# Routed two-layer block: the first layer's weights of a tile brought by a transfer on SyncE's queue instead of a ScalarE copy

**Profiler page.** How to read it: one execution, slowest core, us unless ns; L and a number is a source line. 1 busy time by engine, 2 the same in 40 slices (tenths; PEclk the granted TensorE clock), 3 DMA queues, 4 the chain that set the end, 5 groups by cost and what they waited for, 6 DMA issues and landing times.

```text
span 1291.7 us, 41267 instructions
## 1 busy us (share of the span) xinstructions
PE 1234.7 (96%) x12456; PEld 1102.4 (85%) x12456; DVE 1136.6 (88%) x4481; ACT 1093.5 (85%) x3283; POOL 925.5 (72%) x1495
## 2 busy tenths in 40 slices
PE   7989999999999999999999999999999998889982
PEld 6878888888888888888898888988888888768871
DVE  5999999999999999999999999999999894588873
ACT  5989999999999999999999999999999882778871
POOL 4567777777777777777777777777777663367766
PEclk8999999999999999999999999999999996899996
DMA  5000000000000000000000000000000002523320
GB/s 227 6 10 18 17 16 16 16 16 16 16 16 16 16 16 16 16 16 16 16 16 15 16 14 15 15 16 16 16 16 13 15 15 71 161 84 101 97 81 17
DMA packets 39240, 43.09 MB, mean 33 GB/s; under 512 B 4802, under 2 KB 35398, under 8 KB 38800
## 3 DMA queue, kind: packets, MB, share of 16 engines
q1 hardware_dynamic: 33536, 29.43, 7.4%
q0 software_dynamic: 5648, 13.00, 2.7%
HBM read 25.16 MB, written 18.16 MB: 34 GB/s over the span
## 4 chain that ended last, share of the span: by engine, by line
PE 84%; issue 5%; DVE 4%; POOL 3%; ACT 2%; DMA 0%; another core or an unknown queue 0%; ACTq 0%; POOLq 0%; DVEq 0%
PE psZU L774 17%; PE psS L697 14%; PE psZU L789 14%; PE psP L741 9%; PE psZU L777 7%; PE psT L711 5%; PE psT L712 4%; PE psT L713 4%; PE psT L330 2%; PE psS L310 2%; POOL out L538 2%; PE psP L676 1%; PE psM L820 1%; PE psM L811 1%; PE psT L687 1%
## 5 line engine op out<-in xcount | busy, mean ns | idle before, releaser
L1293 POOL TENSOR_TENSOR softmax<-softmax,rinv 128x256 f32<-128x256 f32 (+1 forms) x512 | 413.8, 830 | 220.4 <-DVE rinv L1027 219.6
L865 ACT ACTIVATE softmax<-softmax,nmax 128x128 f32<-128x128 f32 (+1 forms) x1024 | 454.3, 452 | 17.0 <-DVE nmax L1003 16.7
L1003 DVE CUSTOM_DVE_ANT_0 softmax<-psS,mask 128x128 f32<-128x128 f32 (+1 forms) x1024 | 321.6, 352 | 9.2 <-PE psS L697 1.9
L1012 DVE TENSOR_TENSOR p_both<-psP,p_both 128x768 fp32r<-128x768 f32 x256 | 243.7, 952 | 3.6 <-ACT p_both L829 3.6
L829 ACT ACTIVATE t_hi<-psT 128x512 fp32r<-128x512 f32 x256 | 153.0, 598 | 82.7 <-PE psT L713 79.0
L829 ACT ACTIVATE p_both<-psP 128x768 fp32r<-128x768 f32 x256 | 206.5, 807 | 7.7 <-PE psP L741 7.7
L991 DVE TENSOR_TENSOR t_lo<-psT,t_hi 128x512 fp32r<-128x512 f32 x256 | 175.6, 686 | 37.4 <-ACT t_hi L829 37.3
L865 ACT ACTIVATION_READ_ACCUMULATOR softmax<-softmax,nmax 128x1 f32 x1024 | 200.4, 196 | 0.0
L1032 DVE TENSOR_TENSOR z_lo<-psZU,z_hi 128x512 fp32r<-128x512 f32 x256 | 175.3, 685 | 26.1 <-ACT z_hi L829 24.3
L697 PE MATMUL psS<-t_hi,t_lo 64*128 64x128 f32 (+1 forms) x1024 | 165.4, 318 | 1.7 <-DVE nmax L1003 1.7
L774 PE MATMUL psZU<-p_both,xk_hi 128*128 128x512 f32 x512 | 162.1, 398 | 0.0
(11 more groups left out here) (212 smaller groups left out, 3215.2 us busy)
## 6 DMA issues: line engine op xcount, KB each, us to landing
softmax<-routed_rows SPq DMA_DIRECT2D x39, 260.0 KB, 2.7
routed_rows<-padr SPq DMA_DIRECT2D x8, 520.0 KB, 5.0
wx<-ffn_w SPq DMA_DIRECT2D x2, 2058.0 KB, 12.9
xin<-x SPq DMA_DIRECT2D x32, 128.0 KB, 2.1
xres<-x SPq DMA_DIRECT2D x32, 128.0 KB, 2.0
out<-wq_s,ids POOLq DMA_INDIRECT x78
wup_s<-wup SPq DMA_DIRECT2D x1, 1024.0 KB, 5.0
routed_rows<-pay,dst POOLq DMA_INDIRECT x64
```

The costliest lines, as they stand in the source:

```text
L865: last = nc.scalar.activation(prob[:, pb, h, a:z], nscore[:, (s - lag) % 2, h, a:z], ACT.Exp, bias=nmax[:, pb, h, q:q + 1], scale=-1.0, ac ...
L1003: last = v.tensor_tensor_reduce(nscore[:, n1, h, a:z], psS[:, h, a:z], mask[:, a:z], -1.0, -MASKED, ALU.add, ALU.min, nmax[:, p1, h, q:q + 1])
L1012: v.tensor_tensor(by_half(p_lo, s % 2), psPh, by_half(p_hi, s % 2).bitcast(F32), ALU.subtract).then_inc(S["p_split"], 1)
L1293: last = g.tensor_tensor(pr, pr, rinv[:, p2, :, q:q + 1].broadcast_to([P, 2, z - a]), ALU.mult)
```

**Starting point.**

- median of 3 runs: 1282.72 us (1281.11 to 1283.78)
- profiled execution, its own time: 1293.47 us
- its span: 1291.7 us
- busy over the span: PE, DVE, ACT, POOL: 96%, 88%, 85%, 72%
- granted clock of TensorE, mean: 0.975
- rows of a tile, 260 KB, 39 loads on SyncE's queue: 2.7 us from issue to landing (median)
- padding, 520 KB, 8 stores on SyncE's queue: 5.0 us
- `wup`, 1024 KB, 1 load on SyncE's queue: 5.0 us

**Reference program.**

```python
def _attn(x, w_kv_down, w_kv_up, w_q, w_out):      # 32 blocks of 256 tokens, 16 heads of 64, causal
    kv = (x @ w_kv_down) @ w_kv_up
    ...
    att = softmax(where(causal, q @ k.T * scale, -inf))
    return (att @ v) @ w_out

def _ffn(x, centroids, gamma, beta, W1, b1, W2, b2):   # 8192 tokens of width 128, 8 experts, 512 hidden
    expert = argmax(x @ centroids.T)
    alpha = sigmoid(sum(x * centroids[expert]))
    y = x + relu((layernorm(x) * gamma[e] + beta[e]) @ W1[e].T + b1[e]) @ W2[e].T + b2[e]   # e = expert
    return alpha * y + (1 - alpha) * x

x = x + layernorm(_attn(layernorm(x), ...))
x = x + layernorm(_ffn(layernorm(x), ...))
```

**Patch.** The copy of an expert's two-part first-layer weights from `w1` to `w1st` (128 partitions of 4096 bytes, 512 KB) is no longer a ScalarE instruction but a transfer from SBUF to SBUF, issued by SyncE directly behind the load of the same tile's rows. SyncE now waits for the buffer (`h_done`) and, for tile 0, for the end of the weights' split and of the attention's use of the memory. Each of the two buffers has a semaphore of its own on which TensorE waits.

```diff
--- before.py
+++ after.py
@@ -214,11 +214,12 @@
         gmv = sb("gmv", [P, 2, 2, 2])
         gsd = sb("gsd", [P, 2, 2])
         grs = sb("grs", [P, 2, 2])
-        for n in """pads_ready pad_stored ends_ready table_steps table_ready w1_hi_done w1_split w1st_ready w2st_ready
+        for n in """pads_ready pad_stored ends_ready table_steps table_ready w1_hi_done w1_split w2st_ready
             nt_hi_done nt_ready relu_a relu_d n_tr h_done yt_done yt_ready y_tr g_steps gmv_ready gsd_ready
             grs_ready on_ready res_ready ids_ready""".split():
             S[n] = sem(n)
 
+        w1_loaded = [sem(f"w1_loaded{i}") for i in range(2)]
         f_loaded = [sem(f"f_loaded{i}") for i in range(FU)]
         stored = [sem(f"stored{i}") for i in range(FU)]
 
@@ -271,6 +272,15 @@
                     sp.wait_ge(S["rows_written"], 16 + 32 * (NB - 2))
                 sp.dma_start(fin[:, s], rows[bass.ds(row, T), :].rearrange("(t p) c -> p t c", p=P)
                              ).then_inc(f_loaded[s], 16)
+                if live(2):
+                    sp.wait_ge(S["h_done"], m0 + s - 1)
+                elif s == 0:
+                    sp.wait_ge(S["w1_split"], E)
+                    sp.wait_ge(S["z_ready"], PAIRS * NB)
+                e = sp.value_load(table[0:1, bass.ds(m0 + s, 1), 1], min_val=0, max_val=E - 1)
+                sp.dma_start(w1st[:, s % 2].rearrange("p m f -> p (m f)").bitcast(F32),
+                             w1[:, bass.ds(e, 1)].rearrange("p a m f -> p (a m f)").bitcast(F32)
+                             ).then_inc(w1_loaded[s % 2], 16)
 
             def behind(k):
                 if k == FU - 1:
@@ -300,7 +310,7 @@
                 if live(1):
 
                     pe.wait_ge(S["nt_ready"], m0 + s)
-                    pe.wait_ge(S["w1st_ready"], m0 + s)
+                    pe.wait_ge(w1_loaded[(s - 1) % 2], 8 * m0 + 16 * ((s + 1) // 2))
                     if live(2):
                         pe.wait_ge(S["relu_a"], m0 + s - 1)
                         pe.wait_ge(S["relu_d"], m0 + s - 1)
@@ -370,10 +380,6 @@
                     last.then_inc(S["relu_a"], 1)
                 if live(0):
                     e = act.value_load(table[0:1, bass.ds(m0 + s, 1), 1], min_val=0, max_val=E - 1)
-                    if live(2):
-                        act.wait_ge(S["h_done"], m0 + s - 1)
-                    cp(w1st[:, s % 2].rearrange("p m f -> p (m f)"),
-                       w1[:, bass.ds(e, 1)].rearrange("p a m f -> p (a m f)")).then_inc(S["w1st_ready"], 1)
                     if live(4):
                         act.wait_ge(S["yt_done"], m0 + s - 3)
                         act.wait_ge(S["relu_d"], m0 + s - 3)
```

**Effect.** Slower: a run takes 1.0% more time than it did.

| | before | after |
|---|---|---|
| median | 1282.36 us (1281.11 to 1283.78, 4 runs) | 1298.12 us (1292.23 to 1305.36, 4 runs) |
| ratio, after to before | | 1.0104, 95% interval 1.0058 to 1.015 |
| profiled execution, its own time and span | 1293.47, 1291.7 us | 1292.23, 1290.5 us |
| busy over the span: PE, ACT | 96%, 85% | 95%, 82% |

The change makes the kernel slower by 1.04%, 13.3 us by the ratio (0.0104 x 1282.4). The plain medians lie 15.8 us apart; with four runs that spread over 13 us after the change, the ratio with its interval, 7 to 19 us, is the figure to go by.

A forecast was written before the change was run, and what follows sets the result against it. TensorE was taken to bound the routed stage once the attention drain is over. 1282.7 us, minus 6 for ScalarE's relief, plus 9 for the stall and 2 for the clock, gave 1287.7 us, predicted as 1288, range 1277 to 1300.

The forecast's parts named there:

- TensorE bounds the tiles behind the drain: Routed stage after the attention drain: TensorE busy 39.26 of 40 us in 1180 to 1220, so relief is worth under 1 us.
- the relief gives 6 us in all: 38 copies of 1.06 us leave ScalarE: gain 3 us up to 1140 us, 2 us to 1180 us, 1 us behind.
- 0.1 to 0.2 us a tile: Gain per tile before 1180 us, where ScalarE is at times the engine waited for.
- the padding stores and the load of tile 8 move behind tile 5's first layer: SyncE's queue: stores move from 1097.56 to about 1124 us; tile 8's load is issued near 1137, landed near 1141 us.
- the stall is about 9 us: TensorE waits for tile 8's load, landed near 1141 us, where ScalarE's copy of its transpose now starts at 1132.26 us.
- the clock falls behind the stall, at 2 us: After the stall at tile 8, perhaps 2 us more if TensorE's clock drops.
- in the later tiles the two transfers just fit: 512 KB and 260 KB loads land an estimated 5.5 us after buffer release, within about 6 us; no further gain.

**Why the kernel got slower, and where the prediction was right and wrong.**

The change made the kernel 1.04% slower, and the main cause is the order on SyncE's one queue. (The turn of a tile is TensorE's transpose of its rows, the first work of a slot; token loads bring these rows.) The weight transfer of tile 7 waits for the first layer of tile 5; the eight padding stores (4.1 MB) stand behind that wait in SyncE's program, and the token load of tile 8 behind the stores. TensorE idled 12.69 us for that load. The slot from the turn of tile 7 to that of tile 8 grew from 3.99 to 16.98 us, and that is more than the whole growth of the routed part from tile 3 to tile 38 (147.78 to 159.85 us). With only this delay put into the kernel before, and not one transfer added, TensorE idled 10.96 us and the kernel took 1293.9 us, 0.69% (0.33 to 1.05%) more. With the transfers kept and only the padding spread over the slots, so that the token loads still stood behind the transfer's wait, TensorE waited 9.8 us for them in six places and the kernel took 0.59% (0.23 to 0.95%) more. With each token load issued ahead of that wait as well, TensorE waited 1.1 us for token loads in all and the time was level with the kernel before (ratio 0.9981, 0.9944 to 1.0017).

The forecast was 5 us slower and the measured change is 13.3 us. The direction and the main chain of waits were right, the size was not, and the range up to 1300 us held the result by its width. Point by point:

- That TensorE bounds the tiles behind the drain, so that ScalarE's relief is worth little there: right. From 1180 to 1220 us TensorE was busy 39.26 of 40 us before and 39.40 after, while ScalarE went from 35.24 to 25.97 us.
- That the relief gives 6 us in all: too high. With the copies of tiles 2 to 38 left out altogether, and nothing in their place, the measured ratio was 0.9998 (0.9968 to 1.0027), at most 4.1 us. In the changed kernel the stretches of tiles 3 to 7, 8 to 14 and 14 to 33 were 1.88, 1.47 and 0.52 us shorter, 3.9 us together, but with the padding held back and the copies kept they were shorter by 0.69, 1.25 and 0.87 us, 2.8 us together. So most of the 3.9 isn't the relief, and its worth is open between nothing and 4 us. The term also didn't follow from its own rate: 0.1 to 0.2 us a tile, over the 19 tiles that TensorE turns before 1180 us, is 2 to 4 us there, where the sum put 5.
- That the padding stores and the load of tile 8 move behind tile 5's first layer and open a stall on TensorE: right. The trace has the three in this order: the stores issued from 1111.78 us, the load at 1125.19 us, TensorE's turn at 1129.32 us.
- That the stall is about 9 us: too small, it was 12.69 us. Two terms were short by 2 us each. From the end of tile 5's first layer to the landing of the token load I had 17.5 us (1123.5 to 1141); it took 19.4 us (1109.83 to 1129.27), 1.95 us to the first store's issue, 13.41 us to the token load's issue and 4.08 us to its landing. Of these the first was the one that was off: I had left 0.5 us for it, and SyncE issues the weight transfer of tile 7 in between (1110.51 us). And for the moment when TensorE wants the load I took the start of ScalarE's copy behind it, 8.8 us after the first layer's end; TensorE itself was there after 6.8 us (1116.63 us). A need is read from the engine that waits for the data, not from the next one in the chain.
- That the clock falls behind the stall, at 2 us: the fall happened. From 1120 to 1130 us the granted clock was 0.50 (1.2 GHz), with TensorE busy 0.68 of 10 us, and the first layer after it took 2.53 us where the others take 1.42, which is 1.1 us; the whole cost of the fall wasn't separated from the rest.
- That in the later tiles the two transfers just fit, with no more cost: nearly. From tile 14 to tile 33 there was none (74.69 to 74.17 us), and with little to spare: the buffer that SyncE waited for ahead of tile 27's load was released at 1202.73 us and the load issued at 1205.13 us; with the median of 3.1 us to landing it was there about 5.5 us after the release, and TensorE turned the tile 5.9 us after it. But at tile 37 the token load came 2.49 us late, and the last five tiles took 2.95 us more. SyncE's issue of the transfer ahead of it came 3.2 us after the first layer that released its buffer (1242.05 to 1245.21 us); what held SyncE there isn't shown by the trace. With the token loads ahead of the transfer's wait these five tiles took 21.27 us, against 21.29 before and 24.24 in the changed kernel, so this cost too is gone with the order.
- The sum of 1288 us was 10 us under the measured median of 1298.12, and 8 us under what the ratio gives. About 4 us of it are the stall, 2 to 6 the relief, 3 the tail, and up to 1 goes the other way for the clock. The measured times spread too far (1292 to 1305 us) to divide it more finely.

In the trace the 260 KB load issued behind the padding landed after 4.08 us where the median before was 2.7, with the DMA engines 0.97 busy at 315 GB/s from 1120 to 1130 us. So two things count: the late issue, 13.41 us, and, smaller, the busy DMA engines that the load then finds, 1.4 us. The Trainium skill, in DMA: Bandwidth & Descriptors, section Queues, rings and completion order, says that SyncE and ScalarE each own a row of rings on the same 16 engines and that the descriptors of a ring are consumed in ring order; the 4.08 us beside 2.7 fit that, but the trace doesn't show the order within one DMA engine.

An obvious other place for the transfers, ScalarE's queue where the copy stood, is worse: 1339.8 us, 4.04% (3.5 to 4.58%) over the kernel before. The transfer takes 2.9 us from issue to landing there, and is issued 3.0 us before the first layer starts (1198.70 to 1201.66 us), which then has waited 1.58 us for it. From tile 14 to tile 33 such slots took 103.09 us, against 74.69 before.

**What to carry to other kernels.**

When a copy becomes a transfer, look first at the program of the engine that is to issue it: each wait put there holds back all later issues of that engine, and the cost is what stands behind the wait, not the transfer. Issue loads whose buffers are free ahead of the one that must wait, and move bulk stores out of the way in small pieces. A transfer that takes longer than the copy, here 2.9 us against 1.06 us, must also be issued that much earlier, so the copy's place in the program may be too late for it, as it was here; and relief of an engine that is not the one waited for gives little, here at most 4 us of 40 us of copies.

**What the runs showed of the hardware that was not expected.**

Runs of the same kernel differ by 12 us, and the mean granted clock of TensorE differs with them. In one set of 13 runs the kernel before took from 1281.62 us at a mean granted clock of 0.986 to 1294.01 us at 0.974. The two profiles show where the clock was low. Before, 1070 to 1075 and 1080 to 1100 us:

```profile
1070.00:1075.00 5.00, 5.00 (x41) 4.78 (x42) 3.97 (x17) 1.41 (x2) 2.84 (x6) 0.80 0.09 26
...
1080.00:1090.00 10.00, 10.00 (x47) 9.71 (x45) 2.33 (x8) 1.58 (x3) 0.00 (x0) 0.50 0.76 211
1090.00:1100.00 10.00, 7.21 (x38) 7.06 (x38) 2.73 (x15) 2.83 (x6) 2.28 (x3) 0.50 0.15 50
```

After, the stretch from 1080 us and the one with the stall:

```profile
1080.00:1090.00 10.00, 8.32 (x60) 7.95 (x59) 3.42 (x16) 2.54 (x7) 2.28 (x3) 0.73 0.52 173
...
1120.00:1130.00 10.00, 0.68 (x3) 0.68 (x4) 0.00 (x0) 0.00 (x0) 0.48 (x3) 0.50 0.97 315
```

In the kernel before the clock fell near 1073 us and then stood at 0.50 (1.2 GHz) while TensorE was busy 10.00 of 10 us. TensorE had last waited at 1067.8 us, for 1.15 us, and run without a gap from there to the fall. About half of its time from 1069.6 to 1092.2 us (12.1 us) went to the 64 products of 128x1 of the bias (line 687), in four groups, the first of them ahead of the fall; the products took 318 ns each on the average, against 245 ns in the profile after. In four of the seven profiles this same code kept the full clock to 1080 us or longer (after; the padding alone held back; the copies left out; the token loads ahead), and in the other three the clock fell between 1072 and 1080 us. What decides it from run to run wasn't tried. The first layer of a tile took 2.90 us at the lower clock and 1.41 us at the full one.

The Trainium skill, in TensorE: Matmul & The Clock Gate, Part 1, calls the throttled state the default and says that activity releases it. The stretch with the stall fits that: 0.50 in a wait of 12.69 us, and 0.88 from 1130 to 1140 us, behind it. The stretch of before isn't explained by it: there the clock fell to 0.50 while TensorE was busy throughout by the profile.

In the steady part the transfers inside SBUF cost nothing by their traffic that could be measured: the DMA share rose from 0.33 to 0.67 between 1180 and 1220 us, and TensorE was busy 39.26 us there before and 39.40 us after.
